# A decoder layer with entmax attention: a new order of TensorE's work in a stage, of ScalarE's evacuations, and fewer GpSimd gates

### What does this kernel compute?

```python
def entmax15(x):                      # threshold tau found from the sorted row
    x = (x - jnp.max(x, -1, keepdims=True)) / 2.0
    ...
    return jnp.square(jnp.clip(x - tau_star, 0.0, None))

xi = Q.reshape(B, S, H, hd).transpose(0, 2, 1, 3)      # 4 x 8 heads x 512 x 128
for _ in range(3):
    scores = jnp.einsum('bhsd,hnd->bhsn', xi, K) * beta
    w = entmax15(scores)
    xi = jnp.einsum('bhsn,hnd->bhsd', w, V)
out = xi.transpose(0, 2, 1, 3).reshape(B, S, H * hd) @ Wo.T
```

### What was edited?

TensorE's list for a slot was: scores 0 and 1, first half turned, scores 2 and 3, second half turned, values, query projection, output projection. It becomes: scores 0 to 2, first half turned, score 3, second half turned, query projection, output projection, values. ScalarE's list began with the first square, the evacuation of the last slot's values, the query's evacuation, and the second square; the two evacuations now stand ahead of both squares. GpSimd's small instruction after a wait (the gate) now stands once behind both waits of a stage, which makes four gates a slot at most, not six. The lists of VectorE are as they were.

```diff
-            def wait_for(kind, semaphore, count):
-                pool.wait_ge(semaphore, count)
+            def wait_for(kind, *counts):
+                for semaphore, count in counts:
+                    pool.wait_ge(semaphore, count)
                 pool.tensor_tensor(gate[:, kind, :], ones[:, :], ones[:, :], ALU.add)
-            def raise_to(g, trip, j, n):
+            def raise_to(g, trip, j, n, semaphore, count):
+                counts = [(semaphore, count)]
                 if n + QT > POOL_RING:
-                    wait_for(j - 1, pooled_used, before("pool", g, trip, n - before("pool", g) + QT - POOL_RING))
+                    counts.append((pooled_used, before("pool", g, trip, n - before("pool", g) + QT - POOL_RING)))
+                wait_for(j - 1, *counts)
...
                 if active(g, 0):
-                    scores(g, trip, range(0, 2))
+                    scores(g, trip, range(0, 3))
                 if active(g, VALUES):
                     turn(g, trip, 0)
                 if active(g, 0):
-                    scores(g, trip, range(2, QT))
+                    scores(g, trip, range(3, QT))
                 if active(g, VALUES):
                     turn(g, trip, 1)
-                if active(g, VALUES):
-                    values(g, trip)
                 if q_head(g) is not None:
                     queries(g, trip)
                 k = o_half(g)
                 if k is not None:
                     output_half(k, g, trip)
+                if active(g, VALUES):
+                    values(g, trip)
...
-                if active(g, VALUES):
-                    square(g, trip, 0)
                 if g:
                     evacuate(g - 1, trip)
                 if g >= H:
                     take_query(g - 1, trip)
-                if active(g, VALUES):
-                    square(g, trip, 1)
+                for k in range(2):
+                    if active(g, VALUES):
+                        square(g, trip, k)
                 if EVENTS["late"](g - 1):
                     late_root(g - 1, trip)
```

More of the change, by code:

```diff
@@ L514, in attend @@
         ntau = sb("a_ntau", [P, 2, 3, QT])
-        gate, ones = sb("a_gate", [P, 6, QT]), sb("a_ones", [P, QT])
+        gate, ones = sb("a_gate", [P, 4, QT]), sb("a_ones", [P, QT])
         early_sums, late_sums = sb("a_early_sums", [P, W, 2]), sb("a_late_sums", [P, 2, W, 2])
@@ L630, in slot @@
                 if active(g, 1):
-                    wait_for(2, tau_started, before("start", g, trip))
-                    raise_to(g, trip, 1, n)
+                    raise_to(g, trip, 1, n, tau_started, before("start", g, trip))
                     n += QT
                 if active(g, 2):
-                    wait_for(3, early_steps, early(g - 1, trip))
-                    raise_to(g, trip, 2, n)
+                    raise_to(g, trip, 2, n, early_steps, early(g - 1, trip))
                 if not active(g, WEIGHTS):
@@ L639, in slot @@
                 c = (g - WEIGHTS) % H
-                wait_for(4, late_steps, late(g - 1, trip))
+                wait_for(2, (late_steps, late(g - 1, trip)))
                 for t in range(QT):
@@ L643, in slot @@
                                        ALU.add, ALU.mult).then_inc(weights_added, 1)
-                wait_for(5, weights_added, before("weights", g, trip, QT))
+                wait_for(3, (weights_added, before("weights", g, trip, QT)))
                 for t in range(QT):
```

### What did one profiled run look like?

The page is one execution under the profiler, slowest core; times in us unless marked ns, Lnnn a source line. Parts: engine busy times, 40 slices in busy tenths (PEclk is TensorE's granted clock), DMA queues, the critical chain, the costliest instruction groups (busy, mean ns, idle before and its releaser), DMA issues. The chain is left out here.

```text
span 1839.0 us, 25882 instructions
## 1 busy us (share of the span) xinstructions
PE 1438.4 (78%) x4964; PEld 693.5 (38%) x4984; DVE 1584.4 (86%) x4695; ACT 1284.0 (70%) x2801; POOL 1184.9 (64%) x2154
## 2 busy tenths in 40 slices
PE   6776878998899899899989979988776032218998
PEld 3522433444344355344445434433333021103443
DVE  5666898999999999899999999998845878999887
ACT  1226888998888899889889988888862121345665
POOL 0045888999898899889889989988844171020000
PEclk9888999999999999999999999998889565557999
DMA  6201000000000000000100000010021203000001
GB/s 240 115 0 45 2 1 1 1 1 24 2 1 25 24 2 24 1 1 1 49 1 1 1 1 2 1 47 1 1 92 69 91 0 101 25 0 0 29 25 38
DMA packets 20967, 49.99 MB, mean 27 GB/s; under 512 B 3777, under 2 KB 6337, under 8 KB 18369
## 3 DMA queue, kind: packets, MB, share of 16 engines
q1 hardware_dynamic: 16576, 45.62, 6.7%
q10 hardware_dynamic: 4224, 2.66, 0.5%
HBM read 36.72 MB, written 11.53 MB: 26 GB/s over the span
## 5 line engine op out<-in xcount | busy, mean ns | idle before, releaser
L625 POOL TENSOR_SCALAR a_pooled<-X,a_tau 128x512 f32<-128x512 f32 x768 | 518.0, 689 | 0.0
L1013 DVE BATCH_NORM_STATS2 a_state<-a_pooled 128x6 f32<-128x512 f32 x768 | 503.8, 686 | 1.5 <-POOL a_pooled L625 1.5
L723 PE MATMUL a_score_ps<-kT,xi 128*128 128x512 f32 x768 | 414.8, 657 | 78.0 <-DVE X L1004 42.9
L734 PE MATMUL a_value_ps<-a_wT,v 128*128 128x512 f32 x768 | 351.6, 601 | 0.0
L1004 DVE TENSOR_SCALAR_CACHE_REDUCE X<-a_score_ps 128x512 f32<-128x512 f32 x384 | 260.3, 678 | 97.8 <-PE a_score_ps L723 94.5
L666 PE MATMUL a_turn_ps<-a_ident,X 128*128 128x128 f32 x1536 | 254.9, 294 | 83.6 <-POOL X L646 58.7
L810 ACT ACTIVATE a_wT<-a_turn_ps 128x1024 f32<-128x1024 f32 x192 | 195.2, 1017 | 154.5 <-PE a_turn_ps L666 148.3
L787 ACT ACTIVATE a_summed<-X,a_ntau 128x512 f32<-128x512 f32 x384 | 273.5, 712 | 10.2 <-DVE a_ntau L933 7.0
L666 PEld LDWEIGHTS a_turn_ps<-a_ident,X 128*128 128x128 f32 x1536 | 181.8, 148 | 246.9 <-issue 139.1
L642 POOL TENSOR_SCALAR X<-X,a_ntau 128x512 f32<-128x512 f32 x384 | 259.5, 693 | 8.5
L1009 DVE BATCH_NORM_STATS2 a_state<-a_clipped 128x6 f32<-128x512 f32 x384 | 258.0, 677 | 8.0 <-ACT a_clipped L780 8.0
(11 more groups left out here) (197 smaller groups left out, 1864.5 us busy)
## 6 DMA issues: line engine op xcount, KB each, us to landing
raw<-in_L_ffn_W_dram SPq DMA_DIRECT2D x8, 1024.0 KB, 4.9
X<-in_x_dram SPq DMA_DIRECT2D x4, 1024.0 KB, 18.6
scratch_zT<-p_zT SPq DMA_DIRECT2D x4, 1024.0 KB, 4.4
a_zq<-scratch_zT SPq DMA_DIRECT2D x4, 1024.0 KB, 4.9
a_x<-in_x_dram SPq DMA_DIRECT2D x4, 1024.0 KB, 5.3
X<-in_ctx_dram SPq DMA_DIRECT2D x1, 4096.0 KB, 13.7
out_dram<-f_result SPq DMA_DIRECT2D x16, 256.0 KB, 2.0
scratch_x<-a_x SPq DMA_DIRECT2D x3, 1024.0 KB, 4.8
```

Source lines behind the costliest of these rows:

```text
L625: pool.tensor_scalar(pooled[:, (n + t) % POOL_RING, :], X[:, (g - j) % H, t, :], HUGE, tau[:, g % 2, j - 1, t:t + 1], ALU.min, ALU.max).th ...
L723: pe.matmul(score_ps[:, t % 2, :], xi[:, c, t * P:(t + 1) * P], kT[:, c, :], start=True, stop=True).then_inc(scores_done, 1)
L734: last = pe.matmul(value_ps[:, 0, :], v[:, n, c * HD:(c + 1) * HD], wT[:, n, :], start=n == 0, stop=n == NC - 1)
L1013: vec.bn_stats(early_stats[:, (j - 1) * QT + t, :], pooled[:, (before("pool", g) + k) % POOL_RING, :])\
```

### What were the times without the change?

| | before |
|---|---|
| median of 3 runs | 1844.89 us (1843.51 to 1846.73) |
| the profiled execution | 1840.88 us, its span 1839.0 us |
| PE busy | 1438.4 us (78%) |
| DVE (VectorE) busy | 1584.4 us (86%) |
| ACT (ScalarE) busy | 1284.0 us (70%) |
| POOL (GpSimd) busy | 1184.9 us (64%) |

### What was predicted before the run?

The prediction took a loop from VectorE's take of score 0 through score 2, squares and root to the denominator as the bound: 77 us (projection slots) plus 20 us (plain slots) make +97 us, 1940 us, 1895 to 1985 in 8 of 10 cases.

### Did it help?

The edit cost 7.6% of the run time.

The kernel became slower: 1987.16 us (median of 4 runs, 1981.32 to 1987.98) against 1845.81 us for the kernel before in the same sessions; the ratio is 1.076, with a 95% interval of 1.0735 to 1.0784.

What follows compares the result with a forecast made beforehand.

Steps and rivals of the forecast that it cites:

- Slower, by a loop through the denominator: Output slot: VectorE's take of score 0 to denominator grows from 4.99 to about 6.4 us, loop about 13.75; slower 0.86.
- 1.4 us for each of 55 slots with a projection, 77 us: Slots with a projection: the longer loop through the denominator adds 1.4 us to each of 55, giving 77 us.
- 0.5 us for each of 41 plain slots (those without a projection), 20 us: Plain slots: wait for score 2 goes away, but score 2 and turned halves take longer at lower clock; 20 us more.
- ScalarE's evacuations fit into the longer slot: ScalarE: evacuations no longer fill the time between the squares, which fits into the longer slot; no cost put on it.
- Fewer GpSimd gates change nothing here: GpSimd: fewer gates shorten its list, which does not end this loop; no time put on it.
- The way to a faster kernel (1795 us), VectorE ahead so that score 2 never waits: VectorE's score 2 wait and GpSimd's weights-scores tie go away, root in time: about 0.5 us a slot, 1795 us; faster 0.10.

Runs made afterwards that it cites:

- run 76: Not a run's label: 76 counts L971 instructions (76 of 92); "this run" is the kernel after with a third PSUM bank for scores, 1846.15 us.

### Why was the prediction right in its mechanism and short by a third?

**The main cause of the measured outcome** is the move of score 2, the third of a slot's four score tiles, ahead of the first turned half of the weights. Score 2 needs the PSUM bank that VectorE's take of score 0 frees. So the turned half, ScalarE's two squares and its root behind them come later, and VectorE, whose denominator needs the root, stands idle: that wait grew from 27.3 to 178.7 us. The move alone made 1981.35 us, against 1987.16 for the whole change; with score 2 put back and the rest of the change kept the kernel took 1871.07 us; and with a third bank for the scores, so that score 2 need not wait, the changed order took 1846.15 us, level with the kernel before (ratio 0.9999, 0.9985 to 1.0013).

**Slower, by a loop through the denominator: right.** The way from the take of score 0 to the denominator was forecast to grow from 4.99 to about 6.4 us and the length of a slot from 12.35 to 13.75. In the query slot read here the way grew to 6.10 us and the slot to 13.37.

**1.4 us for each of 55 slots with a projection, 77 us: too much.** The loss was 1.04 us in a query slot and 1.10 in an output slot; the first seven, which hold almost no turned halves yet, lost 0.8 us together. That is 52 us in all (24.9 + 26.3 + 0.8).

**0.5 us for each of 41 plain slots (those without a projection), 20 us: this is the step that failed.** They lost 2.23 us each, 89 us over the 40 whose length the trace gives, and took the time out of the forecast range. The step took the plain slots as already slow, with a wait of VectorE for score 2 to be given back, and the lower clock as a small extra. Three things stood in its place. First, nothing was given back: over these 40 slots VectorE waited 37.4 us for score 2, and 38.6 before. Second, their slowness before was no reserve against the new loop: with TensorE kept busy by unused matmuls a plain slot took 12.33 us in the old order and 13.41 in the new, so the loop costs them 1.08 us as it does the others. Third, the lower clock took two and a half times what it took before: the same matmuls gave back 0.75 us a plain slot in the old order (13.08 to 12.33) and 1.90 in the new (15.31 to 13.41). In the new order score 2 and the first turned half lie on the loop, and TensorE comes to them after an idle wait for VectorE (2.80 us in one such slot): there it took 3.62 us from the start of score 2 to the square, at a granted clock of 0.53, against 2.04 us at 1.00 in a query slot. The granted clock over three plain slots was 0.85, and 1.00 with the unused matmuls. The Trainium skill, page "TensorE: Matmul & The Clock Gate", section "What's actually happening", says that a hardware block sets this clock by how busy the array has been recently; these two numbers agree.

**ScalarE's evacuations fit into the longer slot: right, but only because the loop made it longer.** With score 2 moved alone the time (1981.35 us) was already that of the whole change. With score 2 put back, the evacuations ahead of the squares and the rest of the change still cost 27 us (1871.07 against 1844.23). Some 15 of these lie in the query slots, 0.62 us each, where the first square waited for the evacuations ahead of it; the other 12 were not taken apart.

**Fewer GpSimd gates change nothing here: in line with the runs.** GpSimd's busy time fell by 34 us (1184.9 to 1150.6), while its idle time ahead of the gates grew from 184.7 to 362.4 us. With score 2 moved and all gates kept the time was that of the whole change; the gates were not run alone.

**The way to a faster kernel (1795 us), VectorE ahead so that score 2 never waits:** it did not come about with two banks. VectorE's wait for scores stayed at 87.5 us (94.5 before), because score 2 still starts only 0.73 us after the take of score 0 begins. With a third bank it fell to 33.7 us, but the time only to that of before: query slots stayed 0.60 us longer, their first square now behind ScalarE's evacuations.

### What carries over to other kernels?

Before an operation is moved up an engine's list, look at what it waits for: everything behind it inherits that wait, and what counts is whether one of those results closes a loop back to the engine waited for. Sum the loop from the trace, link by link, and see how much slack its last wait had (here none). In stages where TensorE is idle for part of the time, cost the links on TensorE at the clock that these stages are granted, not at that of the busy stages.

### What did the runs show of the hardware that was not expected?

Adding work made both kernels faster: four matmuls of 128x512 in each of 41 slots without a projection, their result unread, took the kernel before from 1844.23 to 1811.79 us (ratio 0.983, 0.9813 to 0.9846) and the kernel after from 1987.16 to 1910.02. In three such slots the granted clock rose from 0.85 to 1.00 in the kernel after.

With a third PSUM bank for the scores, and the denominator's root in SBUF in place of PSUM for it, small VectorE operations became longer. The denominator (L976) took 357 ns on average in place of 166, and L971, whose operands are the same in both, 394 in place of 166. One L971 of that run, and the GpSimd instructions beside it:

```profile
699.46 2.69 POOL L628 TENSOR_SCALAR a_pooled<-X,a_tau 128x512 f32<-128x512 f32 x4
...
701.72 0.46 DVE L971 TENSOR_SCALAR a_late_sums<-a_late_sums 128x4 f32<-128x4 f32 x1
```

It ends at 702.18, 0.03 us after the last of GpSimd's four. That is the pattern: between 90 and 1330 us of this run 76 of 92 L971 took over 250 ns, and each of them ended 23 to 28 ns after the GpSimd instruction then running. Of 92 denominators 62 took over 250 ns, and they ended 12 to 19 ns after it. With the root in PSUM, in the kernel before, no denominator took over 170 ns, though in 79 of 93 cases a GpSimd instruction ran on past its end by over 60 ns. L971 was short there: where a GpSimd instruction ran at its start (54 of 93 cases), that had only some 40 ns left, in all but one. Which operand ties the two engines was not tried alone.
